# One exponential, a copied high part and one low part for both query halves of an attention tile

**Profile.** The page is one execution under the profiler, slowest core; times in us unless marked ns, Lnnn a source line. Parts: engine busy times, 40 slices in busy tenths (PEclk is TensorE's granted clock), DMA queues, the critical chain, the costliest instruction groups (busy, mean ns, idle before and its releaser), DMA issues.

```text
span 3018.5 us, 39211 instructions
## 1 busy us (share of the span) xinstructions
PE 2963.6 (98%) x13728; PEld 2330.3 (77%) x13728; DVE 2283.7 (76%) x3373; ACT 1661.9 (55%) x3039; POOL 1128.4 (37%) x800
## 2 busy tenths in 40 slices
PE   7999999999999999999999999999999999999999
PEld 7777777766777777776667878888878888888887
DVE  6899999888888888888996488866666666555653
ACT  2488888777788888887875143333333333332221
POOL 0234334332333333333442244444344444535730
PEclk9999999999999999999999999999999999999999
DMA  5545445453455554554845825622533223757874
GB/s 203 172 128 160 149 138 183 127 172 117 121 157 153 154 156 145 177 154 137 249 134 164 264 100 191 193 105 105 211 145 105 105 105 117 254 179 252 264 245 132
DMA packets 328376, 492.10 MB, mean 163 GB/s; under 512 B 34746, under 2 KB 178234, under 8 KB 320116
## 3 DMA queue, kind: packets, MB, share of 16 engines
q1 hardware_dynamic: 328180, 489.60, 50.9%
HBM read 318.58 MB, written 169.87 MB: 162 GB/s over the span
## 4 chain that ended last, share of the span: by engine, by line
PE 84%; DVE 11%; ACT 2%; DMA 1%; issue 1%; SPq 0%; POOL 0%; DVEq 0%; ACTq 0%
PE ps L895 19%; PE ps L896 19%; PE ps L897 19%; PE ps L971 6%; PE ps L990 6%; PE ps L1002 6%; PE ps L1007 6%; DVE mx L1356 3%; DVE pl L1378 3%; ACT ph L1132 1%; ACT pu L1131 1%; DVE wl L1324 1%; PE ps L928 0%; DVE xl L1318 0%; SPq L1643 0%
## 5 line engine op out<-in xcount | busy, mean ns | idle before, releaser
L1131 ACT ACTIVATE pu<-ps 128x512 f32<-128x512 f32 x1024 | 617.9, 603 | 298.3 <-PE ps L990 295.0
L1560 POOL TENSOR_TENSOR pl<-pu,ph 128x512 fp32r<-128x512 f32 x315 | 422.4, 1341 | 944.3 <-ACT ph L1132 944.1
L1356 DVE TENSOR_REDUCE mx<-ps 128x1 f32<-128x512 f32 x1024 | 697.1, 684 | 98.4 <-PE ps L971 89.8
L1132 ACT ACTIVATE ph<-ps 128x512 fp32r<-128x512 f32 x1024 | 616.1, 602 | 0.0
L1378 DVE TENSOR_TENSOR pl<-pu,ph 128x512 fp32r<-128x512 f32 x709 | 546.3, 772 | 62.0 <-ACT ph L1132 59.1
L895 PE MATMUL ps<-bh,gh 128*128 128x512 f32 x1208 | 471.9, 391 | 4.8 <-DVE bl L1441 2.5
L896 PE MATMUL ps<-bh,gl 128*128 128x512 f32 x1208 | 470.8, 390 | 0.0
L897 PE MATMUL ps<-bl,gh 128*128 128x512 f32 x1208 | 470.6, 390 | 0.0
L971 PE MATMUL ps<-kst,qst 128*128 128x512 f32 x1024 | 408.1, 399 | 14.4 <-DVE mx L1356 13.5
L1002 PE MATMUL ps<-ph,vt 128*65 128x512 f32 x1024 | 407.6, 398 | 0.7 <-ACT uu L1138 0.6
L990 PE MATMUL ps<-qst,kst 128*128 128x512 f32 x1024 | 404.4, 395 | 3.8 <-ACT ph L1132 3.4
(11 more groups left out here) (144 smaller groups left out, 5152.0 us busy)
## 6 DMA issues: line engine op xcount, KB each, us to landing
graw<-in_wgu SPq DMA_DIRECT2D x42, 1024.0 KB, 5.1
sraw<-a_d SPq DMA_DIRECT2D x56, 704.0 KB, 4.9
qst<-q_d SPq DMA_DIRECT2D x192, 128.0 KB
kst<-k_d SPq DMA_DIRECT2D x192, 128.0 KB
a_d<-hs SPq DMA_DIRECT2D x88, 256.0 KB, 2.2
traw<-in_wd SPq DMA_DIRECT2D x77, 256.0 KB, 5.2
tt<-in_wd SPq DMA_DIRECT2D x77, 256.0 KB, 5.3
q_d<-stg SPq DMA_DIRECT2D x64, 256.0 KB, 2.6
```

Of the source, the lines that this page charges most:

```text
L1131: e.activation(pu[sl][:, :], bk[:, :], ACT.Exp, scale=SCALE).then_inc(s["a_p"], 1)
L1132: e.activation(ph[sl][:, :], bk[:, :], ACT.Exp, scale=SCALE).then_inc(s["a_ph"], 1)
L1356: e.reduce_max(mx[:, j % 2, t, half:half + 1], ps[2 + bank_of["a", j, t, half]][:, :], AX.X).then_inc(s["v_mx"], 1)
L1560: e.tensor_tensor(pl[sl][:, :], pu[sl][:, :], ph[sl][:, :], ALU.subtract).then_inc(s["g_pl"], 1)
```

**Old kernel.**

| what | value |
|---|---|
| median of 3 runs | 3022.99 us (3018.28 to 3023.03) |
| the profiled execution: its time, its span | 3020.37 us, 3018.5 us |
| TensorE busy | 2963.6 us (98%) |
| VectorE busy | 2283.7 us (76%) |
| ScalarE busy | 1661.9 us (55%) |
| GpSimd busy | 1128.4 us (37%) |

**Reference program.**

```python
x = x + attention(layernorm(x))     # softmax(q k^T / sqrt(32)) v, then the output projection
h = layernorm(x)
x = x + (silu(h @ W_gate.T) * (h @ W_up.T)) @ W_down.T
```

**Change tried.** The second scores of a tile go for both halves into one tensor `pp` of two PSUM banks. ScalarE makes one exponential of 1024 columns and copies the high part from `pu`; one low part of 1024 columns follows, on GpSimd for 3 of 8 pairs (before 5 of 16 halves). There are 3 buffers of 1024 columns (before 5 of 512), and the high part of the third moves to other memory from head 20 on, with waits for that. The context product of a pair is issued two pairs after its scores. First scores take banks 2 and 3, filler groups banks 6 and 7, each the one left longest. The constant rows of `qst` and `kst` are set by GpSimd at the start.

```diff
-NPU = 5
-LAG = 3
+NPU = 3
+LAG = 1
+PAIRS = ALL * TT
+MOVED = 20
-POOL_PL = (1, 4, 7, 10, 13)
+POOL_PL = (1, 4, 6)
...
-        if t == 0:
-            until("mst", j)
-        step("p", j, t, half)
-        rest.append((j, t, half))
-        if len(rest) > 1:
-            pend.append(rest.pop(0))
-            step("pl", *pend[-1])
+        if half == 0:
+            if t == 0:
+                until("mst", j)
+            step("p", j, t)
+            rest.append((j, t))
+            if len(rest) > 1:
+                pend.append(rest.pop(0))
+                step("pl", *pend[-1])
+            current = pend.pop(0) if len(pend) > LAG else None
...
-        if len(pend) > LAG:
-            context(*pend.pop(0))
+        if current:
+            context(*current, half)
...
+        phs = [at(f"ph{i}", (76, 84, 149, 32)[i], [P, 2, 512], f32r) for i in range(NPU + 1)]
...
-                    pe.wait_ge("a_ph", n - 2)
-                    e.matmul(ps[(n - 1) % 2][:, :], kst[j % 3][:, tile_of(t)], qst[j % 3][:, halves(half)],
+                    pe.wait_ge("a_p", of_pair_tile(j, t) - 1)
+                    e.matmul(pp[:, 0, :], kst[j % 3][:, tile_of(t)], qst[j % 3][:, halves(0)], start=True, stop=True)
+                    e.matmul(pp[:, 1, :], kst[j % 3][:, tile_of(t)], qst[j % 3][:, halves(1)],
                              start=True, stop=True).then_inc(s["p_st"], 1)
...
-                    act.wait_ge("p_pv", n - NPU)
-                    e.activation(pu[sl][:, :], bk[:, :], ACT.Exp, scale=SCALE).then_inc(s["a_p"], 1)
-                    e.activation(ph[sl][:, :], bk[:, :], ACT.Exp, scale=SCALE).then_inc(s["a_ph"], 1)
+                    act.wait_ge("p_pv", 2 * (n - NPU))
+                    e.activation(pu[sl][:, :, :], pp[:, :, :], ACT.Exp, scale=SCALE).then_inc(s["a_p"], 1)
+                    if j >= MOVED:
+                        act.wait_ge("v_wl", of_split(NW - 1))
+                    act.wait_ge("a_p", n)
+                    e.activation(ph_of(j, t)[:, :, :], pu[sl][:, :, :], ACT.Copy).then_inc(s["a_ph"], 1)
...
-                        e.tensor_tensor(pl[sl][:, :], pu[sl][:, :], ph[sl][:, :], ALU.subtract).then_inc(s["v_pl"], 1)
+                        e.tensor_tensor(pl[sl][:, :, :], pu[sl][:, :, :], ph_of(j, t)[:, :, :], ALU.subtract).then_inc(s["v_pl"], 1)
```

More of the change, by code:

```diff
@@ L382, in inverse @@
         defer(6 if c < B * KT - 1 else 4, "zinv", c)
-    last = 2 * ALL * TT
+    last = 2 * PAIRS
+    current = None
     for u in range(last):
@@ L427, in schedule @@
     while pend:
-        context(*pend.pop(0))
-        due()
+        j, t = pend.pop(0)
+        for half in range(2):
+            context(j, t, half)
+            due()
     c = sums.pop(0)
@@ L681, in of_pair, with of_pair_tile @@
     return 4 * (i + 1) if n == 2 else 16 + 8 * (i + 1)
+def of_pair_tile(j, t):
+    return j * TT + t + 1
 def on_pool(n):
-    return n % 16 in POOL_PL and n // 16 < ALL - 1
+    return n % TT in POOL_PL and n // TT < ALL - 1
 def pool_lows(n):
-    heads = min(n // 16, ALL - 1)
-    return heads * len(POOL_PL) + (sum(m < n % 16 for m in POOL_PL) if heads < ALL - 1 else 0)
+    heads = min(n // TT, ALL - 1)
+    return heads * len(POOL_PL) + (sum(m < n % TT for m in POOL_PL) if heads < ALL - 1 else 0)
 class Line:
@@ L712 @@
         "d_ys0", "d_ys1", "d_ys2", "a_e", "v_e", "d_bs", "a_bh", "v_bl", "d_g0", "d_g1", "g_s", "a_gh", "v_gl",
-        "p_g", "a_x", "v_po", "a_sl", "v_h", "g_hs", "v_ms", "g_t", "a_th", "v_tl", "a_sh", "v_sl", "a_dx", "v_dp", "g_y", "d_out", "p_y", "v_one"] + [f"d_x{t}" for t in range(4)] + [f"d_t{i}" for i in range(CH)] + [f"d_a{q}" for q in range(7)]
+        "p_g", "a_x", "v_po", "a_sl", "v_h", "g_hs", "v_ms", "g_t", "a_th", "v_tl", "a_sh", "v_sl", "a_dx", "v_dp", "g_y", "d_out", "p_y", "v_one", "g_one"] + [f"d_x{t}" for t in range(4)] + [f"d_t{i}" for i in range(CH)] + [f"d_a{q}" for q in range(7)]
 SEMS += [f"d_wo{half}{n}" for half in range(2) for n in range(2)]
@@ L724, in program @@
         s = {name: ctx.enter_context(nc.semaphore(name)) for name in SEMS}
-        ps = [ctx.enter_context(nc.psum_tensor(f"ps{i}", [P, 512], f32)) for i in range(8)]
+        pp = ctx.enter_context(nc.psum_tensor("pp", [P, 2, 512], f32))
+        ps = [pp[:, 0, :], pp[:, 1, :]] + [ctx.enter_context(nc.psum_tensor(f"ps{i}", [P, 512], f32)) for i in range(2, 8)]
         def sb(name, shape, dt=f32):
@@ L752, in program, with ph_of @@
         kst = [at(f"kst{i}", 52 + 8 * i, [P, S], f32r) for i in range(3)]
-        pu = [at(f"pu{i}", 72 + 4 * i, [P, 512]) for i in range(NPU)]
-        pl = [at(f"pl{i}", 72 + 4 * i, [P, 512], f32r) for i in range(NPU)]
-        ph = [at(f"ph{i}", 74 + 4 * i, [P, 512], f32r) for i in range(NPU)]
+        pu = [at(f"pu{i}", 72 + 8 * i, [P, 2, 512]) for i in range(NPU)]
+        pl = [at(f"pl{i}", 72 + 8 * i, [P, 2, 512], f32r) for i in range(NPU)]
+        phs = [at(f"ph{i}", (76, 84, 149, 32)[i], [P, 2, 512], f32r) for i in range(NPU + 1)]
+        def ph_of(j, t):
+            i = (of_pair_tile(j, t) - 1) % NPU
+            return phs[i + (i == NPU - 1 and j >= MOVED)]
         uu = [at(f"uu{i}", 92 + 4 * i, [65, S]) for i in range(2)]
@@ L890, in pe_program, with claim @@
             pe = Line(e, s)
-            freed, groups = {}, 0
-            a_free, scored = [("v_mx", 0), ("v_mx", 0)], 0
+            freed = {}
+            def claim(bank, name, n):
+                if bank in freed:
+                    pe.wait_ge(*freed[bank])
+                freed[bank] = (name, n)
+                return ps[bank]
             def product3(dst, ah, al, bh, bl, k, last):
@@ L897, in product3 @@
                 return e.matmul(dst, ah, bl, start=False, stop=last)
-            for what, *at_ in plan:
+            for step in plan:
+                what, *at_ = step
                 if what == "tr":
@@ L902, in pe_program @@
                     if n == 1:
[L903 to L906, removed]
+                        bk_t = claim(bank_of["tr", n, t, g], "v_xl", of_tr(n, t, g))
                         src = turn[n][t]
                     elif n == 0:
-                        bk = ps[2 * (t % 2) + g]
+                        bk_t = ps[2 * (t % 2) + g]
                         src = ln_n[t % 4]
@@ L913, in pe_program @@
                     else:
-                        bk, src = tr_bank(n, t, g), turn[n][t]
+                        bk_t, src = tr_bank(n, t, g), turn[n][t]
                         if t >= 2:
@@ L918, in pe_program @@
                         elif n == 2:
-                            pe.wait_ge("a_ph", of_tile(ALL - 1, TT - 1, 1))
+                            pe.wait_ge("a_p", PAIRS)
                             pe.wait_ge("v_mx", of_tile(ALL - 1, TT - 1, 1))
                             pe.wait_ge("v_ml", ALL)
+                            if 2 * t in freed:
+                                pe.wait_ge(*freed[2 * t])
+                                pe.wait_ge(*freed[2 * t + 1])
                         else:
@@ L927, in pe_program @@
                     for k in range(4):
-                        i = e.transpose(bk[:, P * k:P * k + P], src[:, P * (4 * g + k):P * (4 * g + k) + P], idt[:, :])
+                        i = e.transpose(bk_t[:, P * k:P * k + P], src[:, P * (4 * g + k):P * (4 * g + k) + P], idt[:, :])
                     i.then_inc(s["p_tr"], 1)
@@ L943, in pe_program @@
                     z, w = tile_of(t), 3 * g % 2
-                    i = product3(ps[6 + nb][:, 0:256], xh[:, k, z], xl[:, k, z], wh[:, w, k, :], wl[:, w, k, :], k, k == KT - 1)
+                    i = product3(bk[:, 0:256], xh[:, k, z], xl[:, k, z], wh[:, w, k, :], wl[:, w, k, :], k, k == KT - 1)
                     if k == KT - 1:
@@ L951, in pe_program @@
                     if k == 0:
-                        nb = groups % 2
-                        groups += 1
                         pe.wait_ge(*of_weights_of(u))
                         pe.wait_ge("v_xl", of_tr(c // KT, TT - 1, 1))
-                        pe.wait_ge(*freed[nb])
-                        freed[nb] = ("v_ql", of_qk(c, kind, half))
+                        bk = claim(bank_of["qk", c, kind, half], "v_ql", of_qk(c, kind, half))
                     cols, z = tile_of(c % 2), halves(half)
-                    i = product3(ps[6 + nb][:, :], wh[:, u % 2, k, cols], wl[:, u % 2, k, cols], xh[:, k, z], xl[:, k, z], k, k == KT - 1)
+                    i = product3(bk[:, :], wh[:, u % 2, k, cols], wl[:, u % 2, k, cols], xh[:, k, z], xl[:, k, z], k, k == KT - 1)
                     if k == KT - 1:
@@ L964, in pe_program @@
                     j, t, half = at_
-                    n = scored % 2
-                    scored += 1
                     pe.wait_ge(f"d_st{j % 3}", 112 * (j // 3) + 96)
[L968 to L971, removed]
+                    pe.wait_ge("g_one", 9)
+                    bk_a = claim(bank_of[step], "v_mx", of_tile(j, t, half))
```

(95 more changed lines are left out.)

8 lines of the change are left out of this document (2 added, 6 removed).

**After the run.** New time over old: 1.0059, so slower.

The changed kernel takes 3039.5 us (median of 4 runs, 3036.34 to 3043.78), against 3023.01 us before: a ratio of 1.0059, 95% interval 1.0047 to 1.0072. It is 16.5 us slower. The profiled execution has a span of 3038.7 us against 3018.5. All ratios and intervals in this document compare fast executions; one of the kernel before, timed beside the experiments, took 14099.79 us and is left out by that.

The account below looks back on a forecast made before the run. The prediction took TensorE to bound the kernel, with only its waits to be won. From 3023 us it took 20 us for earlier maxima and added 6 us for misses, about 3009 us, range 2984 to 3030.

Parts of the forecast that it names:

- That TensorE sets the pace and only its waits can be won: From 800 to 1000 us TensorE is busy 199.72 of 200 us; no matmul goes, so only its waiting can be won.
- The durations at 1024 columns: Side engines: VectorE low part 1.39 us, about 98 us less in all; ScalarE passes 1.05 us each; GpSimd about 2.7 us.
- I credit half to two thirds of the 34.1 us, about 20 us: First score product's weight load waits 34.1 us behind VectorE's maximum; relieving VectorE wins about 20 us of it.
- 6 us for "occasional misses" in the new latency: Context product comes some 6.9 us after its pair's scores begin; it fits with less slack, so 6 us are charged.
- GpSimd's longer low part counted only as its own latency: A pair's low part on GpSimd takes about 2.7 us instead of 1.34, within the path from scores to context product.
- The strongest way to slower, TensorE waiting at each pair with a GpSimd low part: TensorE waits 0.15 us or more at each of 189 pairs, 28 us, nothing won from VectorE: 3051 us; slower overall 0.21.

**Why the prediction was wrong.**

The forecast was 3009 us: 20 us won and 6 us lost against 3023. Measured were 3039.5 us, 16.5 us lost.

The main cause of the 16.5 us: longer instructions on the side engines hold up short work that TensorE waits for. It has two parts. First, at each head's end ScalarE's 0.58 us copy of the finished context, which frees the PSUM bank of the next head's sum, stood behind a 1024-column exponential and a 1024-column copy; with it issued between the two the kernel took 3028.57 us instead of 3039.5. Second, in the last four of the 64 heads, where TensorE fell back by 9.1 us, two of VectorE's low parts in a row stood still, the first beside GpSimd's output-bias addition and the second beside GpSimd's low part of 1024 columns (2.4 us each). With the bias additions left out the kernel took 3027.08 us and fell back by nothing in those heads. With GpSimd's low parts cut in two it took 3029.56 us and fell back by 2.7 us there. With the early copy and the cut together it took 3016.02 us, 0.23% faster than the kernel before.

That both are causes is shown; how the 16.5 us divide between them is less sure. Which of two instructions is blocked hangs on some 0.1 us in their starts, and each of the edits also moved those: at one of the two places of the last heads a block was gone only because VectorE's instruction now began first, 0.16 us ahead of the bias addition with the low parts cut, 0.12 us ahead of GpSimd's low part with the early copy. That is luck, and in the traces 4 of the early copy's 10.9 us were gained in those heads, and some 3 of the cut's 9.9 us ahead of them, for a reason that is not shown.

Point by point:

- **That TensorE sets the pace and only its waits can be won**: right in the main. It does the same 13728 products. Of the 20.2 us between the two profiled spans 10 are idle time of TensorE, and 10 are busy time (2973.6 us against 2963.6), part of it products at half the pace behind a long wait.
- **The durations at 1024 columns**: close. VectorE's low part 1.39 us estimated, 1.305 measured; ScalarE 1.05 us each, 1.025 and 1.061 measured; GpSimd 2.7 us, 2.44 measured. VectorE's low parts fell by 126 us, not 98; the busy time of the whole engine fell by 88.
- **"I credit half to two thirds of the 34.1 us, about 20 us", since VectorE's maxima free the score banks sooner**: this step failed. The weight loads' wait for the maxima was 34.1 us before and 36.6 after. Even with the early copy and the cut low parts it was 29.5 us, some 5 us less. The credit was also too large at the start, for only 12.7 us of the 34.1 showed on the products themselves. The traces point to moments at which VectorE is several instructions behind, not to its mean load, and the bigger blocks that lower the load lengthen such a moment: the longest wait grew from 1.4 to 3.4 us.
- **6 us for "occasional misses" in the new latency**: the place was wrong and the sum too small. The prediction followed one pair from scores to context product, and there it was right, with 1.0 us of waits for VectorE's low part and less waiting for the score banks than before (4.1 us of the weight loads against 8.3). It did not ask what else stands in the ScalarE queue behind the two long instructions: the copy at the head's end was in no term. The first context products of the heads started 12.2 us late in all, 1.2 before, and 10.9 us came back with the early copy.
- **GpSimd's longer low part counted only as its own latency**: this failed too. It also stops VectorE's low part, which took 2.65 and 2.88 us beside it where 1.22 is its own work. These blocks came right behind one beside a bias addition (3.38 and 2.93 us), which is as long as before the change. Two in a row made the first scores wait 3.1 and 3.5 us; TensorE then ran some products at the 1.2 GHz level, 0.43 us apart instead of 0.23, so that a stretch of 10 us held 28 products where an undisturbed one holds 45.
- **The strongest way to slower, TensorE waiting at each pair with a GpSimd low part**: the time went that way, but not by that mechanism; only 0.5 us of waits for GpSimd's low part show.

The change also chooses banks anew. The choice by longest rest, worked out over the order of steps, gives every one of the 176 filler groups and 1088 uses of the first-score banks the bank it had before: it explains nothing. Not settled is a wait of 3.4 us for a filler bank in the output projection behind the last head, 1.4 us before. It was 2.4 to 3.2 us in the single traces of the runs, faster and slower, and some of the 16.5 us may be there. Why the cut of GpSimd's low parts together with the early copy leads the kernel before by 3.2 us after four heads and by 7.7 us after 24, in the one trace that it has, is open as well.

**What to carry to other kernels.**

When two instructions are merged into one, the fixed cost saved is won only if that engine is the limit; the queue behind the longer instruction is held up in any case. List every short instruction of that engine that frees a PSUM bank or buffer for the limiting engine, and issue it ahead of the long ones, between the parts of a pair if need be. Keep GpSimd's instructions short, and not close behind each other, where VectorE has two-input work in SBUF beside them. Expect that an edit elsewhere shifts which of the two is blocked. And read the longest single wait and duration of a group, not the mean: here the mean of VectorE's low parts was the same, 1304 and 1305 ns, in kernels 10 us apart.

**What the runs showed of the hardware.**

A VectorE subtraction with both inputs in SBUF (1.22 us alone) took 3.38 and 2.65 us when it started beside a running GpSimd addition or subtraction of 1024 columns, and ended 1.08 and 1.07 us after GpSimd's instruction. The block goes both ways: in the kernel with GpSimd's low parts cut in two, VectorE's subtraction began 0.16 us before GpSimd's addition and took 1.29 us, and the addition took 3.41 us where 2.41 is usual. The maxima, which read PSUM, kept their 0.69 us. The Trainium skill ("SBUF — State Buffer", "Who interferes with whom") describes the ports as an exclusive lock, says that the order of issue decides who blocks, and names these two-input instructions; the trace agrees in both orders.

After waits of 3.1 to 3.5 us TensorE's granted clock in the window of 10 us was 0.83 or 0.86, with products 0.43 us apart for some 3 us, so that such a wait cost more than its length.
